# One looked-up field instead of two, the outer contraction and the MLP one tile later, and the L1 contractions with 256 moving weight columns

## What was changed

The number of hot fields goes from two to one, so tiles 1 to 15 gather 31 fields. The three contractions into L1 now hold the activations stationary and move 256 weight columns, so that L1 comes out with the samples on the partitions; two transposes (`turn_l1`) bring it back before the bias and the MLP. In `step`, the outer contraction and the MLP belong to tile x = t - 2, and the lookup to tile t + 1. The transposes have one PSUM buffer in place of two, and the field sums get a PSUM bank of their own. A few SBUF tiles share space, and the hot table is loaded whole.

```diff
-        hot_raw = sb("hot_raw", [P, C1, HC])
+        row_of = raw
+
+        hot_raw = sb("hot_raw", [P, NH, C1, HC])
         hot_tab = sb("hot_tab", [P, NH, 3, C1, HC], BF16)
...
-        ps_t = pb("ps_t", [P, 2, KQ, TB])
+        ps_t = pb("ps_t", [P, KQ, TB])
...
-        ps_s = ps_mlp[:, DH, :]
+        ps_s = pb("ps_s", [P, 4, TB])[:, 0, :]
+        l1_out = ps_l1[:, 0:DH, :].rearrange("p d n -> p (d n)")
...
                 if j == NQ - 1 and not (isinstance(t, int) and t == 0):
                     pe.wait_ge(hot_in_emb, t * NH)
-                if not (isinstance(t, int) and t == 0 and j < 2):
-                    pe.wait_ge(lin_ready, quarter(t, j - 2))
+                if not (isinstance(t, int) and t == 0 and j == 0):
+                    pe.wait_ge(lin_ready, quarter(t, j - 1))
                 for k in range(KQ):
                     c = j * CQ + 2 * k
-                    mm = nc.tensor.transpose(ps_t[:, j % 2, k, :],
-                                             emb[:, parity, c:c + 2, :].rearrange("p c e -> p (c e)"), id_sb[:])
+                    mm = nc.tensor.transpose(ps_t[:, k, :], emb[:, parity, c:c + 2, :].rearrange("p c e -> p (c e)"),
+                                             id_sb[:])
                 mm.then_inc(transposed, 1)
 
             def sum_halves(t):
                 pe.wait_ge(half_ready, t + 1)
-                pe.wait_ge(y_ready, t + 1)
                 for h in range(2):
                     mm = nc.tensor.matmul(ps_s[:, h * HB:(h + 1) * HB], stack_sb[:, h, :], s_half[:],
                                           start=(h == 0), stop=(h == 1))
@@ -256,6 +260,7 @@
             def grams(t, parity, g):
                 if g == 0:
                     pe.wait_ge(spread, quarter(t, NQ - 1))
+                    pe.wait_ge(hot_in_emb, HOT_LAST if isinstance(t, int) and t == NT - 1 else (t + 1) * NH)
                 if not (isinstance(t, int) and t == 0 and g < 2):
                     pe.wait_ge(gram_lo_moved, quarter(t, g - 2))
                     pe.wait_ge(gram_hi_moved, quarter(t, g - 2))
@@ -267,34 +272,34 @@
                 mm.then_inc(gram_done, 1)
 
...
             def contract_linear(t, parity, lo, hi):
-                for i in range(lo, hi):
-                    k, d = divmod(i, DH)
-                    if d == 0 and k % KQ == 0:
+                for k in range(lo, hi):
+                    if k % KQ == 0:
                         pe.wait_ge(lin_ready, quarter(t, k // KQ))
-                    nc.tensor.matmul(ps_l1[:, d, :], wz_sb[:, k, d * P:(d + 1) * P], linT[:, parity, k, :],
-                                     start=(i == 0), stop=False)
-
-            def contract_inner(t, lo, hi):
-                if lo == 0:
-                    pe.wait_ge(gram_lo_moved, quarter(t, NQ - 1))
-                    pe.wait_ge(gram_hi_moved, quarter(t, NQ - 1))
-                for i in range(lo, hi):
-                    d, j = divmod(i, JW)
-                    mm = nc.tensor.matmul(ps_l1[:, d, :], wpi_sb[:, j, d * P:(d + 1) * P], gram[:, j, :],
-                                          start=False, stop=False)
-                if hi == INN:
-                    mm.then_inc(inner_done, 1)
-
-            def contract_outer(t, lo, hi):
-                if lo == 0:
-                    pe.wait_ge(pairs_ready, t + 1)
-                for i in range(lo, hi):
-                    d, c = divmod(i, NR)
+                    nc.tensor.matmul(l1_out, linT[:, parity, k, :], wz_sb[:, k, :], start=(k == 0), stop=False)
+
+            def grams_moved(t):
+                pe.wait_ge(gram_lo_moved, quarter(t, NQ - 1))
+                pe.wait_ge(gram_hi_moved, quarter(t, NQ - 1))
+
+            def contract_inner(t):
+                for j in range(JW):
+                    mm = nc.tensor.matmul(l1_out, gram[:, j, :], wpi_sb[:, j, :], start=False, stop=False)
+                mm.then_inc(inner_done, 1)
+
+            def contract_outer(t):
+                pe.wait_ge(pairs_ready, t + 1)
+                for c in range(NR):
                     k = P if c < NR - 1 else E
-                    mm = nc.tensor.matmul(ps_l1[:, d, :], wpo_sb[0:k, c, d * P:(d + 1) * P], pairs[0:k, c, :],
-                                          start=False, stop=(i == DH * NR - 1))
-                if hi == DH * NR:
-                    mm.then_inc(l1_done, 1)
+                    mm = nc.tensor.matmul(l1_out, pairs[0:k, c, :], wpo_sb[0:k, c, :],
+                                          start=False, stop=(c == NR - 1))
+                mm.then_inc(l1_done, 1)
+
+            def turn_l1(t):
+                pe.wait_ge(l1_copied, t + 1)
+                pe.wait_ge(y_ready, t + 1)
+                for d in range(DH):
+                    mm = nc.tensor.transpose(ps_mlp[:, d, :], l1_rows[:, d * P:(d + 1) * P], id_sb[:])
+                mm.then_inc(l1_turned, 1)
 
...
-            LIN, INN, OUT = DH * FH, DH * JW, DH * NR
-
-            def step(t, parity, use, last=False):
-                b, before = t - 1, 1 - parity
-                contract_linear(b, before, 0, LIN // 2)
+            def step(t, parity, use, first=False, last=False):
+                b, before, x = t - 1, 1 - parity, t - 2
+                if not first:
+                    contract_outer(x)
                 sum_halves(b)
                 grams(b, before, 0)
                 grams(b, before, 1)
-                contract_linear(b, before, LIN // 2, 3 * LIN // 4)
+                if not first:
+                    turn_l1(x)
+                contract_linear(b, before, 0, 6)
+                if not first:
+                    layer1(x)
+                contract_linear(b, before, 6, 10)
+                transposes(t, parity, use, 0)
+                if not first:
+                    layer2(x)
                 grams(b, before, 2)
-                contract_linear(b, before, 3 * LIN // 4, LIN)
+                contract_linear(b, before, 10, 14)
+                if not first:
+                    layer3(x)
                 grams(b, before, 3)
-                transposes(t, parity, use, 0)
-                contract_inner(b, 0, INN)
-                spread_quotients(t)
-                contract_outer(b, 0, OUT // 2)
+                contract_linear(b, before, 14, FH)
                 transposes(t, parity, use, 1)
-                contract_outer(b, OUT // 2, OUT)
-                fetch_hot(t, 0)
-                layer1(b)
-                fetch_hot(t, 1)
-                layer2(b)
-                layer3(b)
+                grams_moved(b)
+                if not last:
+                    spread_quotients(t + 1)
+                contract_inner(b)
+                if not last:
+                    for n in range(NH):
+                        fetch_hot(t + 1, n)
                 transposes(t, parity, use, 2)
                 if last:
-                    contract_linear(t, parity, 0, LIN // NQ * (NQ - 1))
+                    contract_outer(b)
+                    turn_l1(b)
+                    layer1(b)
+                    contract_linear(t, parity, 0, KQ)
+                    layer2(b)
+                    contract_linear(t, parity, KQ, 2 * KQ)
+                    layer3(b)
+                    contract_linear(t, parity, 2 * KQ, 3 * KQ)
                 transposes(t, parity, use, 3)
 
             pe.wait_ge(id_loaded, 2 * DMA_INC)
             for j in range(NQ):
                 transposes(0, 0, 1, j)
+            pe.wait_ge(hot_split, NH * C1)
+            spread_quotients(1)
+            for n in range(NH):
+                fetch_hot(1, n)
             pe.wait_ge(wz_loaded, DMA_INC)
             pe.wait_ge(wpi_loaded, DMA_INC)
             pe.wait_ge(wpo_summed, SUM_STEPS)
             pe.wait_ge(mlp_loaded, 6 * DMA_INC)
-            pe.wait_ge(hot_split, NH * C1)
-            step(1, 1, 1)
+            step(1, 1, 1, first=True)
             with pe.Fori(0, NT // 2 - 2) as u:
                 step(u * 2 + 2, 0, u + 2)
                 step(u * 2 + 3, 1, u + 2)
             step(NT - 2, 0, NT // 2)
             step(NT - 1, 1, NT // 2, last=True)
             t, parity = NT - 1, 1
-            contract_linear(t, parity, LIN // NQ * (NQ - 1), LIN)
+            contract_linear(t, parity, 3 * KQ, FH)
             grams(t, parity, 0)
             sum_halves(t)
             grams(t, parity, 1)
             grams(t, parity, 2)
             grams(t, parity, 3)
-            contract_inner(t, 0, INN)
-            contract_outer(t, 0, OUT)
+            grams_moved(t)
+            contract_inner(t)
+            contract_outer(t)
+            turn_l1(t)
             layer1(t)
             layer2(t)
             layer3(t)
...
+            def copy_l1(t):
+                dve.wait_ge(l1_done, t + 1)
+                nc.vector.tensor_copy(l1_rows[:], l1_out).then_inc(l1_copied, 1)
+
             def bias_l1(t):
-                dve.wait_ge(l1_done, t + 1)
+                dve.wait_ge(l1_turned, t + 1)
                 for d in range(DH):
```

(124 more changed lines are left out.)

## What the kernel has to compute

```python
# B = 2048 samples, in 16 tiles of 128; F, V, E, D1, DD, L2 = 32, 6250, 64, 256, 16, 128; all float32
emb = tables[jnp.arange(F)[None, :], sparse]                  # (B, 32, 64), rows of 256 bytes
Lz = jnp.einsum('bfe,dfe->bd', emb, Wz) + bz                  # linear part
inner = jnp.einsum('bie,bje->bij', emb, emb)                  # 32x32 Gram matrix of each sample
Lp_inner = jnp.einsum('bij,dij->bd', inner, Wpi) + bpi
s = emb.sum(axis=1)
outer = s[:, :, None] * s[:, None, :]
Lp_outer = jnp.einsum('bij,dij->bd', outer, Wpo) + bpo
L1 = Lz + Lp_inner + Lp_outer + B1
h = jnp.tanh(jnp.concatenate([L1, dense], axis=1) @ W1 + b1)
h = jnp.tanh(h @ W2 + b2)
out = (h @ W3 + b3)[:, 0]
```

## Baseline

| quantity | value |
| --- | --- |
| median of 3 executions | 925.43 us (921.18 to 925.78) |
| profiled execution: its time / its span | 931.03 us / 929.1 us |
| TensorE matmul busy | 683.0 us, 74% |
| VectorE / ScalarE busy | 386.9 us, 42% / 353.2 us, 38% |
| GpSimd busy | 455.1 us, 49%, 482 gathers |
| mean granted TensorE clock | 0.904 |
| chain that ended last, share by engine | PE 65%, DVE 13%, ACT 10%, issue 6%, POOL 3%, DMA 1% |

### One profiled run, no edit

One profiled execution on the slowest core, in us unless ns is written; L12 is line 12 of the kernel. 1 busy time (PEld: TensorE's weight loads), 2 busy tenths in 40 slices (PEclk: granted clock), 3 DMA queues, 4 the chain that ended last, 5 costly groups with the idle time before them and its releaser, 6 DMA issues.

```text
span 929.1 us, 13027 instructions
## 1 busy us (share of the span) xinstructions
PE 683.0 (74%) x4946; PEld 577.5 (62%) x4946; DVE 386.9 (42%) x880; ACT 353.2 (38%) x900; POOL 455.1 (49%) x486
## 2 busy tenths in 40 slices
PE   0006877969787787978778797877978777797877
PEld 0006766667666666767666676766666675676667
DVE  2446335362534435253353526335353532524351
ACT  1655234351624334161433516234351523426151
POOL 6777777663655456364545636454463545100000
PEclk9999798998998998997989889897989979798998
DMA  8735335351423425152242514224252422302020
GB/s 297 246 40 74 30 30 74 24 74 15 70 18 27 58 18 73 12 71 16 24 61 17 73 13 70 16 23 64 15 74 14 69 15 23 55 1 50 1 45 6
DMA packets 54827, 46.33 MB, mean 50 GB/s; under 512 B 9556, under 2 KB 46308, under 8 KB 54020
## 3 DMA queue, kind: packets, MB, share of 16 engines
q0 software_dynamic: 15424, 15.83, 20.7%
q1 hardware_dynamic: 39380, 30.21, 14.1%
HBM read 44.94 MB, written 1.06 MB: 50 GB/s over the span
## 4 chain that ended last, share of the span: by engine, by line
PE 65%; DVE 13%; ACT 10%; issue 6%; POOL 3%; DMA 1%; DVEq 0%; ACTq 0%; SPq 0%
PE ps_l L294 17%; PE ps_g L310 13%; PE ps_g L266 9%; PE ps_l L283 9%; PE ps_l L274 8%; ACT xg L586 6%; DVE rot_pairs L517 4%; POOL emb L228 3%; DVE linT L497 2%; PE ps_mlp L320 2%; DVE gram L397 2%; PE ps_t L244 2%; DVE one_hot L476 2%; ACT gram L397 2%; PE ps_mlp L252 2%
## 5 line engine op out<-in xcount | busy, mean ns | idle before, releaser
L228 POOL DMA_INDIRECT emb<-tables,row_of x482 | 454.9, 944 | 339.6 <-PE ps_t L244 199.5
L586 ACT COPY xg<-linT 64x256 f32<-64x256 f32 x256 | 161.7, 632 | 288.9 <-DVE linT L497 286.6
L294 PE MATMUL ps_l<-rot_pairs,wpo_sb 128*128 128x128 f32 (+1 forms) x1088 | 162.5, 316 | 68.4 <-DVE rot_pairs L519 68.4
L294 PEld LDWEIGHTS ps_l<-rot_pairs,wpo_sb 128*128 128x128 f32 (+1 forms) x1088 | 154.3, 228 | 75.3 <-DVE rot_pairs L519 71.3
L397 DVE COPY gram<-ps_g 32x64 f32<-32x64 f32 x512 | 138.3, 270 | 65.8 <-PE ps_g L266 58.8
L397 ACT COPY gram<-ps_g 32x64 f32<-32x64 f32 x512 | 139.3, 272 | 39.7 <-PE ps_g L266 33.7
L274 PE MATMUL ps_l<-linT,wz_sb 128*128 128x128 f32 x1024 | 128.7, 283 | 25.3 <-DVE wpo_sb L561 24.5
L274 PEld LDWEIGHTS ps_l<-linT,wz_sb 128*128 128x128 f32 x1024 | 120.9, 196 | 30.2 <-issue 25.3
L310 PE MATMUL ps_g<-hot_tab,one_hot 128*128 128x448 bf16 x630 | 124.2, 353 | 0.0
L283 PE MATMUL ps_l<-gram,wpi_sb 128*128 128x128 f32 x512 | 83.1, 340 | 30.2 <-DVE gram L397 19.1
L283 PEld LDWEIGHTS ps_l<-gram,wpi_sb 128*128 128x128 f32 x512 | 80.5, 252 | 33.6 <-DVE gram L397 33.6
(11 more groups left out here) (47 smaller groups left out, 283.9 us busy)
## 6 DMA issues: line engine op xcount, KB each, us to landing
rot_pairs<-s_scratch SPq DMA_DIRECT2D x16, 544.0 KB
rot_pairs<-s_scratch SPq DMA_DIRECT2D x16, 512.0 KB
emb<-tables,row_of POOLq DMA_INDIRECT x482, 3.3
hot_raw<-hot_t SPq DMA_DIRECT2D x2, 1568.0 KB, 8.7
wpo_sb<-wpo_a SPq DMA_DIRECT2D x1, 2176.0 KB, 21.4
rot_pairs<-wpo_b SPq DMA_DIRECT2D x1, 2176.0 KB, 26.6
wz_sb<-wz_t SPq DMA_DIRECT2D x1, 2048.0 KB, 13.5
wpi_sb<-wpi_t SPq DMA_DIRECT2D x1, 1024.0 KB, 15.9
```

Source lines behind the costliest of these rows:

```text
L228: nc.gpsimd.indirect_dma_start(out=emb[:, parity, c, :], out_offset=None, in_=rows, in_offset=bass.IndirectOffsetOnAxis(ap=row_of[:, t * F ...
L294: mm = nc.tensor.matmul(ps_l1[:, d, :], wpo_sb[0:k, c, d * P:(d + 1) * P], pairs[0:k, c, :], start=False, stop=(i == DH * NR - 1))
L586: last = nc.scalar.copy(xg[g * E:(g + 1) * E, parity, :, f0:f0 + KQ], src.rearrange("p k b -> p b k"))
```

## Timing with the edit

New time over old: 0.7342, so faster.

The changed kernel takes 678.76 us, median of 4 runs (677.66 to 679.51), against 925.21 us before: ratio 0.7342, 95% interval 0.7319 to 0.7366. The profiled execution took 677.66 us, with a span of 675.8 us. The prediction said 668 us and a range of 655 to 705.

A forecast was written before the change was run, and what follows sets the result against it. GpSimd's gathers were to bound the kernel: 43.3 + 15 x 38.7 = 624 us, plus 37 us at the end, 661, with landing and a few stops 668 us; 8 in 10 between 655 and 705.

The forecast's parts named there:

- The stops and the clock behind them: TensorE's waits inside a tile for pairs and sums: both vanish, and about 4 us of slow-clock excess go with them.
- the sums' stop: TensorE's wait for the field sums, in an 8.6 us stretch half idle: filled by the earlier tile's outer contraction, about 8 us.
- the pairs' stop: TensorE's wait before the outer contraction: vanishes with that contraction's move; 34 records behind it took 6.32 us, later 3.99.
- the way by DRAM: The pairs' return through DRAM, named as what TensorE stops for inside the tile; no size of its own given.
- The width: 256-wide matmuls into L1: half the count but the same columns streamed, worth only some tenths of a microsecond.
- TensorE's tile: TensorE's time per tile after the change: 43.65 - 4.1 - 4 + 0.5 = 36 us, with few stops.
- GpSimd as the new limit: Gathers on GpSimd, one every 1.25 us, 31 a tile: 38.7 us a tile, last ones at 624 us.
- The end: From the last transposes to the kernel's end: the old kernel's 37 us, unshrunk, added after the last gathers at 624 us.

## Review

### Why the prediction was right, and where it was not

**The main cause.** The time went down because TensorE's in-order stream no longer stands still twice in each tile, and because one table lookup is gone. In steps on the kernel before, each step one execution but for the first and the last: 930 us; with one looked-up field in place of two 851.4 us (79 less); with VectorE also forming the pairs before it marks the one-hot matrix 764.0 us (87 less); the whole change 678.8 us (85 less). The last step is the outer contraction, put a tile later into the stop in which TensorE waited for the field sums: with that one call moved back in the changed kernel it took 766.1 us, 87 us more, and TensorE again stood 7.15 us in a tile and ran behind it at half clock. The two removed stops are thus about 170 of the 250 us. With the second lookup alone put back, the changed kernel took 734.6 us: the dropped lookup is worth 56 us there.

**The stops and the clock behind them: right in sum, wrong in the cause of one.** The prediction had both stops vanish because the outer contraction moved. For the sums' stop the runs show it. For the pairs' stop they show that the move was not needed: with the outer contraction back in its own tile TensorE still had no wait for pairs, and in the kernel before with one looked-up field, the outer contraction untouched, swapping VectorE's pairs and marking took the 3.57 us wait away. What made that wait is VectorE's order: the marking waited 5.12 us for TensorE, and the pairs queued behind it. The prediction had named the way by DRAM; once the pairs came first, VectorE formed them without a wait for the DMA. Whether the move alone would have hidden the wait, with the old order on VectorE, was not run.

The clock was counted rightly as part of each stop. Behind the pairs' wait the 34 records of half an outer contraction took 6.90 us and without it 4.15; behind the sums' stop of 7.15 us the clock granted was 0.50, and 32 Gram records took 3.79 us against 2.06 without the stop. The Trainium skill, "TensorE: Matmul & The Clock Gate", section "Loop structure matters more than you think", warns that a long wait inside a loop drops the clock for the matmuls after it; this case's traces agree, by the 3.79 against 2.06 us.

**The width: right.** The prediction gave the 256-column matmuls only tenths of a microsecond. With 128-column ones in the changed kernel, the same activations stationary, the ratio to before was 0.7341 against 0.7342. There GpSimd sets the pace and would hide a small cost, but the records bound it: in the chains of waits 34 float32 records of 256 columns took 7.55 us, twice 34 of 128 columns 2 x 3.99 = 7.98 us. The time goes with the columns that move.

**TensorE's tile: the number right by luck, since two terms missed against each other.** The prediction had 36 us of work with few stops. One early tile of the changed kernel, in which TensorE waited for no gather and kept its full clock, took 35.85 us: 32.87 us busy, 3 us less than forecast, and two stops on which the prediction had put no number, 1.05 us for the last Gram moves and 1.93 us for VectorE's copy out of the single transpose buffer. With one gather less in a tile the middle tiles took 37.53 us, since the outer contraction mostly ran at a lower clock behind that last stop (9.12 us in place of 7.70). GpSimd's 38.7 us hid all this.

**GpSimd as the new limit: right.** One gather starts every 1.25 us and 31 make 38.7 us; nine tiles of the middle took 38.68 us on average. The last gather was forecast at 624 us and started at 623.81. With one gather less in 14 tiles the kernel took 665.1 us, 13.6 less. But GpSimd leads by only 1.2 us a tile over the 37.53; behind it TensorE is next.

**The end: the term that was mis-sized, and on the wrong path.** The prediction let the last transposes follow the last gathers at once, added the old kernel's 37 us from there to the end, and came to 661, then with 7 us for landing and stops in the middle to 668. The 37 us are right: in the chain of waits the last transposes start at 638.71 us, and 675.8 - 638.7 = 37.1. But from the last gather to them it is 638.7 - 623.8 = 14.9 us and not the 7 allowed. TensorE waited for a gather for the last time at 588.47 us, for one of the tile before the last. From there its own stream set the time, and in this stream the outer contraction, the MLP of the tile before and three quarters of the last linear contraction stand ahead of the last transposes. These 7.9 us, the 1.9 us by which the profiled execution's time exceeds its span (the sum went by spans), and the 1.1 us between that execution and the median make up the miss of 10.8 us within rounding. It stayed inside the range of 655 to 705. No run changed the order at the end, so what another order would give there is open.

**What stays open.** The MLP's move, the spreading of the Gram moves, the lookup one tile ahead and the single transpose buffer were not run alone. The kernel before with one looked-up field and the pairs first, and the changed kernel with its outer contraction back in its own tile, differ by them and the width and took 764.0 and 766.1 us.

### What to carry to other kernels

In this kernel a stop of TensorE cost itself and often a slow clock behind it, so first look at what the engine could do there that belongs to an earlier tile, and whether the producer that it waits for is itself queued behind an instruction that waits for this engine; swapping two calls was worth as much here as the software pipelining. Once the stops go, reckon the next engine's pace from its start interval (0.94 us busy plus 0.30 us between), not from its busy share: GpSimd stood at 49% before and set the time afterwards. And at the end of a pipelined loop count what stands in program order ahead of the last tile's first instruction, not only what its data needs.

### What the runs showed of the hardware

- An indirect gather of 128 rows of 256 bytes occupied GpSimd for 0.94 us in the median, and the next started 1.25 us after it, with the DMA engines between 3 and 9 tenths busy. That interval, not the landing, was the price here (31 of them are the 38.7 us of a tile): landing took 3.3 us in the median (2.5 at least) and was overlapped. The Trainium skill, "DMA: Bandwidth & Descriptors", section "Anatomy of one DMA", puts a fixed 2.0 us on a transfer from GpSimd and says that most of it is the completion. The landings of 32 KB measured here are longer than that, and as all gathers have one size, no run shows how much of them is fixed.
- The clock behind a stop isn't a fixed fee. In the changed kernel the same 34 outer records took 7.70 us behind a wait of 1.93 us for a copy (at 128.96 us, clock 1.00) and 9.48 us behind another of 1.93 us (at 164.83 us, clock 0.82); 7.70 us behind one of 3.52 us for gathers, and 9.38 us behind one of 4.78 us.
